# Order of work in causal and local attention: sums two sequences ahead, input turned and copies taken earlier in a slot

**Trace summary.** The page is one execution under the profiler, slowest core; times in us unless marked ns, Lnnn a source line. Parts: engine busy times, 40 slices in busy tenths (PEclk is TensorE's granted clock), DMA queues, the critical chain, the costliest instruction groups (busy, mean ns, idle before and its releaser), DMA issues. The chain is left out here.

```text
span 2267.1 us, 43092 instructions
## 1 busy us (share of the span) xinstructions
PE 1838.2 (81%) x11614; PEld 1239.9 (55%) x11615; DVE 1298.8 (57%) x3761; ACT 1115.8 (49%) x3629; POOL 978.4 (43%) x1371
## 2 busy tenths in 40 slices
PE   4665788888889598888889688788887888879991
PEld 2543455555544355555553366566665666658881
DVE  4775566666633366666643346555555555576675
ACT  3443466655652266556553255454454444544444
POOL 0001344444410244444440186666566665664432
PEclk8776899999999799999999899999999999999995
DMA  3004993000000000000000200000000000002213
GB/s 109 28 19 60 122 120 40 0 0 0 1 5 0 11 1 0 0 0 0 0 1 0 79 1 3 10 5 6 5 7 9 5 6 5 8 13 60 55 54 117
DMA packets 67469, 54.84 MB, mean 24 GB/s; under 512 B 6656, under 2 KB 61312, under 8 KB 66816
## 3 DMA queue, kind: packets, MB, share of 16 engines
q1 hardware_dynamic: 62976, 44.38, 12.0%
q0 software_dynamic: 4352, 8.95, 1.2%
HBM read 42.28 MB, written 28.48 MB: 31 GB/s over the span
## 5 line engine op out<-in xcount | busy, mean ns | idle before, releaser
L553 POOL TENSOR_TENSOR b_rot<-b_k_unit,b_tables 128x512 f32<-128x512 f32 x64 | 81.6, 1274 | 380.7 <-DVE b_k_unit L918 241.5
L632 PE MATMUL banks<-ident,b_rot 128*128 128x128 f32 x1024 | 148.8, 293 | 64.0 <-DVE b_rot L923 37.4
L808 ACT ACTIVATE b_prob<-banks,b_neg,b_q_scale 128x128 f32<-128x128 f32 x256 | 115.8, 452 | 120.8 <-DVE b_neg L954 120.8
L632 PEld LDWEIGHTS banks<-ident,b_rot 128*128 128x128 f32 x1024 | 118.1, 149 | 95.4 <-issue 55.0
L1670 DVE TENSOR_REDUCE c_neg<-banks 128x1 f32<-128x128 f32 x256 | 72.4, 283 | 168.6 <-PE banks L1401 153.7
L1314 POOL TENSOR_SCALAR c_prob<-c_prob,c_inv_sum 128x128 f32<-128x128 f32 x128 | 77.3, 604 | 168.4 <-DVE c_inv_sum L1676 168.3
L1553 ACT ACTIVATE c_prob<-banks,c_neg 128x128 f32<-128x128 f32 x128 | 46.8, 366 | 204.4 <-DVE c_neg L1671 204.4
L623 PE MATMUL banks<-b_wqkv,b_h 128*128 x256 | 125.7, 615 | 15.4 <-POOL b_h L548 8.6
L810 ACT ACTIVATE b_prob<-banks,b_neg,b_q_scale 128x192 f32<-128x192 f32 x256 | 128.8, 503 | 0.0
L1681 DVE COPY c_prob_t<-banks 128x384 f32<-128x384 f32 x128 | 71.2, 556 | 92.1 <-PE banks L1411 87.1
L799 ACT ACTIVATE b_prob_t<-banks 128x384 f32<-128x384 f32 x128 | 62.7, 490 | 120.5 <-PE banks L660 120.2
(11 more groups left out here) (354 smaller groups left out, 5374.5 us busy)
## 6 DMA issues: line engine op xcount, KB each, us to landing
expert_rows<-in_pad SPq DMA_DIRECT2D x8, 2064.0 KB, 47.2
d_x_row<-expert_rows SPq DMA_DIRECT2D x72, 64.5 KB, 1.9
d_w<-in_d_w SPq DMA_DIRECT2D x2, 2048.0 KB, 10.3
x_fea<-in_x_fea SPq DMA_DIRECT2D x16, 128.0 KB, 2.3
x_tok<-in_x SPq DMA_DIRECT2D x16, 128.0 KB, 2.3
out_x<-d_res SPq DMA_DIRECT2D x8, 256.0 KB, 2.3
b_wqkv<-in_b_wqkv SPq DMA_DIRECT2D x1, 1536.0 KB, 8.4
d_w<-in_c_w SPq DMA_DIRECT2D x1, 1536.0 KB, 11.8
```

The source lines that it names most:

```text
L553: nc.gpsimd.tensor_tensor(by_head(rot_k[j][:, 0, :]), by_head(k_unit[:, :]), table(l, 2, j), ALU.mult)
L632: last = mm(bank(b)[:, c * P:(c + 1) * P], src[:, w, c * P:(c + 1) * P], M.ident[:, :], is_transpose=True, start=(w == 0), stop=(w == 1))
L808: a(own_p[:, k, 0:P], bank(b)[:, 0:P], ACT.Exp, bias=own_n[:, k, 0:1], scale=q_scale[u][:, 0, 2 * p + k:2 * p + k + 1], accum_out=own_s[:, ...
```

**Timings so far.**

- time, median of 3 (lowest to highest): 2268.21 us (2266.06 to 2271.18)
- the profiled execution: its time, its span: 2268.99 us, 2267.1 us
- TensorE matmuls busy: 1838.2 us, 81%
- VectorE busy: 1298.8 us, 57%
- ScalarE busy: 1115.8 us, 49%
- GpSimd busy: 978.4 us, 43%
- mean granted TensorE clock: 0.927 of full speed

**Reference program.**

```python
# second sublayer, each layer
q = l2norm(q) * qs
k = l2norm(k) * ksc
q, k = rotary_xpos(q, k)
o = local_attention(q, k, v)          # softmax over a window of 64 and the one before
...
x = _layernorm(x + _L0_ffn_ref(x, ...))   # the sum is z, the result x2
# third sublayer
a = jnp.einsum('nhtd,nhsd->nhts', q, k) * scale
a = jnp.where(causal[None, None, :, :], -jnp.inf, a)
a = jax.nn.softmax(a, axis=3)
y = jnp.einsum('nhts,nhsd->nthd', a, v).reshape(n, t, -1)
return y @ w_o
...
x = _layernorm(x + _L1_attn_ref(x, ...))   # x3
```

**Change tried.** In causal attention GpSimd adds z of the sequence after the next in slot 4 (only the first sequence still adds the next one's z, in slot 0); TensorE turns x2 at the end of slot 2, not in the middle of slot 3; ScalarE copies the turned x2 (slot 3) and the turned x3 (slot 7) ahead of that slot's exponentials. In local attention VectorE copies the turned probabilities ahead of the sums of squares (slots 1 and 3). No instruction is added or removed.

```diff
--- before.py
+++ after.py
@@ -979,10 +979,10 @@
                 ahead = {1: (1, 1), 3: (2, 0)}.get(p)
                 if ahead and not coming(at, ahead[0]):
                     ahead = None
+                if exists(at, p, 2):
+                    take_turned(c - 2)
                 if ahead:
                     sums(l, s + ahead[0], ahead[1])
-                if exists(at, p, 2):
-                    take_turned(c - 2)
                 if p in (0, 2) and coming(at, 1):
                     take_rotated(1 - u, p // 2)
                 if p == 1 and exists(at, 0, 2 * PAIRS):
@@ -1258,6 +1258,7 @@
         bank = M.bank
         block = ctx.enter_context(nc.Block())
         nothing = lambda *a: None
+        nearly = lambda s: isinstance(s, int) and s >= SEQ - 2
 
         def before_start(eng, names):
             for name in names.split():
@@ -1316,9 +1317,11 @@
 
             def slot(s, u, p, first, last, older):
                 g = s * PAIRS + p
-                if p == 0 and not last:
+                if p == 0 and first:
                     sum_z(s + 1)
                 normalise(g, p)
+                if p == 4 and not nearly(s):
+                    sum_z(s + 2)
                 if p == 3 and not last:
                     keep_x2(s + 1, 1 - u)
                 if p == 6 and older:
@@ -1473,8 +1476,6 @@
                     weigh(s, g - 3, u, p - 3)
                 elif not first:
                     weigh(s - 1, g - 3, 1 - u, p - 3 + PAIRS)
-                if p == 3 and not last:
-                    turn_x2(s + 1, 1 - u)
                 if p == 4 and not first:
                     project_o(s - 1, 1 - u, 0, (S["logits_read"], C + s - 1) if last else (S["v_copied"], C + 4 * s + 5))
                 if p == 6 and not last:
@@ -1489,6 +1490,8 @@
                     turn_prob(g - 2, p - 2 + PAIRS)
                 if p == 0 and not last:
                     turn_z(s + 1, False)
+                if p == 2 and not last:
+                    turn_x2(s + 1, 1 - u)
                 if p == 3 and not last:
                     values(s + 1, 1 - u, 0)
                 if p == 4 and not first:
@@ -1580,15 +1583,15 @@
 
             def slot(s, u, p, first, last, older):
                 g = s * PAIRS + p
+                if p == 3 and not last:
+                    high(s + 1, 1 - u)
+                if p == 7 and not first:
+                    take_x3(s - 1)
                 exponentials(g, p)
                 if p > 2:
                     take_o(s, g - 3, u, p - 3)
                 elif not first:
                     take_o(s - 1, g - 3, 1 - u, p - 3 + PAIRS)
-                if p == 3 and not last:
-                    high(s + 1, 1 - u)
-                if p == 7 and not first:
-                    take_x3(s - 1)
                 if p == 6 and not last:
                     take_values(s + 1, 1 - u, 2)
                 if p == 7 and not last:
```

**Effect.** Faster: a run takes 6.3% less time than it did.

| | before | after |
|---|---|---|
| time, median of 4 | 2268.05 us | 2126.56 us (2121.39 to 2126.95) |
| ratio after to before, 95% interval | | 0.9365 [0.9351, 0.9379] |
| span of the profiled execution | 2267.1 us | 2124.8 us |
| TensorE matmuls busy | 1838.2 us, 81% | 1806.1 us, 85% |
| granted TensorE clock | 0.927 | 0.937 |

The account below looks back on a forecast made before the run. TensorE, working in fixed order, was taken to set the pace in causal attention. Terms -60 - 28 - 40 + 17 = -111, with some 7 us more from its clock, gave 2268 - 118 = 2150 us, range 2115 to 2195.

Parts of the forecast that it names:

- The wait for z: Causal attention: TensorE's 14 waits for the turn of z, 62.3 us, should all but go with z added earlier: -60 us.
- The clock: TensorE's clock should dip less without the long stalls: some 7 us more gained, a guess.
- The copies of x3 and x2: Causal attention: 70% of TensorE's 40.4 us of waits for ScalarE's copies goes, -28; the rest returns as waiting for normalised x2.
- Local attention: Output projection's 39.8 us wait for the copied turned probabilities goes, -40; later sums of squares cost +17 on VectorE's path.
- the +17: Local attention, slots with p = 3: sums start 0.56 us later on VectorE's path, 30 x 0.56 = +17 us.
- The way to the other side: GpSimd limits the causal stage, z's wait moves to normalised probabilities, 62 later sums reach the end: 2303 us; slower 0.04.

**Why the prediction was right in sign and range, and short in size.**

The prediction was 2150 us (2115 to 2195) for a measured 2126.56: a forecast gain of 118 us, a measured one of 141.5 us, ratio 0.9365 [0.9351, 0.9379].

**The main cause.** TensorE, in its fixed order, stood about 4.2 us in 12 of the 16 sequences of causal attention for a sum (z) that GpSimd could have added half a sequence earlier, and then ran 3 to 6 us at half clock. With the sum alone taken two sequences ahead the kernel took 2201.14 us, 69.7 us less than the kernel before in the same comparison: about half of the gain. The rest is the earlier turn of x2 and copies of x2 and x3 (34.3 us alone) and the copy ahead of the sums of squares in local attention (35.9 us alone). The three make 139.9 us and so add up to the whole, within the spread of the runs.

**The wait for z, predicted -60: the mechanism was right, the count too high.** The list gave 62.3 us in 14 waits. One of the 14, 9.95 us, stood at the head of the stage ahead of the first z, where this change moves nothing; it is 10.3 us after. The other 13 went, 52.4 us. With z alone moved, TensorE's idle time in the stage fell by 40.1 us, as the small waits for q and k (3.1 to 8.1 us), those ahead of the weighing of the values (3.8 to 8.4) and others grew behind it.

**The clock, guessed at 7 us: the step that was mis-sized most.** The prediction said that the clock should dip less without the long stalls, and gave it a guess. In the trace the 12 stalls of 4.1 to 4.3 us are each followed by a stretch at a granted clock of 0.50 (1.2 GHz): over the 6 us behind them the mean is 0.50 in six cases and 0.54 to 0.72 in the others, and in one of the slowest 28 matmuls took 5.8 us. TensorE's busy time in the causal stage was 563.37 us before and 540.61 after, and 536.49 with z alone moved: 23 to 27 us. That the stall itself is the cause was tried directly. With the sum of z behind the same sends as before, but 14 needless matmuls (3.46 us) put into each stall, the clock behind it stayed at 1.00 (2.4 GHz) and the kernel took 2246.15 us, 24.7 us less than before. So the waits that this order removes, 52.4 us in all, cost their own length and about half as much again. The Trainium skill, page "TensorE: Matmul & The Clock Gate", section "HAM oscillation — how this bites in real kernels", describes a kernel whose array falls back to half rate at every wait for data and pays for it on each round; this trace agrees for the 12 waits of 4.1 to 4.3 us, with a stretch at 0.50 behind each of them, while behind the one of 1.79 us the clock is 1.00.

**The copies of x3 and x2, predicted -28 (70% of 40.4): right, a little low.** The two waits fell from 21.1 and 19.3 us to none and 0.9, the one for x2 itself rose from 2.3 to 6.9 us, less than the 12 us that the prediction let return. Alone, this part gained 34.3 us. Before that run I held that the wait for z would swallow the gain from x3, as it comes later in the same sequence. It swallowed 8.4 of the 21.1 us: the wait for z grew only from 62.3 to 70.7 us. GpSimd's chain to z ran through TensorE's wait for x3 too: the inverses of the row sums stand on VectorE behind a copy of what TensorE turns behind that wait.

**Local attention, predicted -40 + 17 = -23: the gain was right, the cost was not.** The wait of the output projection for the copy fell from 39.8 to 1.6 us, and with the copy first in slot 1 alone (the sums are taken in slots 1 and 3) the kernel gained 36.1 us, as much as with both slots (35.9). Slot 3 did pay a price of about the size forecast, but not where the prediction put it, on VectorE's path. ScalarE takes the roots, which wait for the later sums, ahead of its copy of the values (L795), and TensorE waits 20.8 us for that copy, 28 times 0.7 us. In one sequence, before and then with slot 3 alone changed:

```profile
394.33 0.60 ACT L795 ACTIVATE b_v<-banks 128x512 f32<-128x512 f32 x1
394.36 0.69 DVE L932 COPY b_v<-banks 128x512 f32<-128x512 f32 x1 [0.31 <-PE banks L639]
```

```profile
395.12 0.68 DVE L932 COPY b_v<-banks 128x512 f32<-128x512 f32 x1
...
395.49 0.60 ACT L795 ACTIVATE b_v<-banks 128x512 f32<-128x512 f32 x1
```

Counted from the first matmul of the values (391.61 and 392.40), VectorE starts its copy of them at 2.75 us before and 2.72 us then, ScalarE its own at 2.72 and 3.09 us. The prediction's counts were also a little high: slot 3 takes sums 28 times, not 30, and both slots together 58 times, not 62, which lowers the +17 by 1 us and the 2303 us of the other side by 2 us. What the prediction left out is that slot 3 gains as well: the values' own wait of 12.9 us for the same copy goes, and that wait is listed short (0.47 us, where the work behind it starts 0.73 us earlier once it is gone). With slot 3 alone changed the kernel took 2269.15 us, 0.9993 [0.9984, 1.0002] of before: gain and cost cancel.

**The way to the other side** (GpSimd limits the causal stage, and the wait only moves to the normalised probabilities, 2303 us) did not come. That wait is 8.5 us after, 6.3 of it once in the first sequence, and 6.2 us before, 5.6 of it once in the first sequence.

The sum as it turned out, by the parts alone: -70 for z with its clock (predicted -67), -34 for x2 and x3 (-28), -36 for local attention (-23). That z comes so near is luck, two errors that cancel, 20 us too much wait removed and 20 too little clock.

**What to carry to other kernels.**

When an engine with a fixed order waits for a small operation of another engine, look for what stands ahead of that operation in the other engine's list, and move it there as early as its data allow; the order alone was worth 6% here. Price a long stall of TensorE by its length and by the stretch at half clock behind it, read from windows around several such stalls, as the stretch differs from one to the next. A listed wait is the idle time between records, so before a small one is used for a sum, take the distance between starts on both sides; and count out of a group the one wait at the head of a stage, which a new order doesn't reach.

**What the runs showed of the hardware that was not expected.**

The size of the clock's part: in this kernel, whose TensorE is otherwise busy, 12 stalls of 4.1 to 4.3 us cost 23 to 27 us of slower matmuls. And work that nobody needs can pay: groups of matmuls of 3.46 us each, put into these 12 stalls and the one of 1.79 us, made the kernel 24.7 us faster though z was added no earlier in GpSimd's list.

The shorter stalls of x2 and x3 (1.5 us at most) did nothing of the kind. The 6 us around the wait of 1.54 us for x3, which ends at 1509.1 us in the trace of the kernel before, run at 1.00 (window, its length, each engine's busy us, then the granted clock):

```profile
1505.00:1511.00 6.00, 4.42 (x33) 3.15 (x34) 2.21 (x8) 3.15 (x12) 4.99 (x6) 1.00 0.04 12
```

With x2 turned earlier and the copies of x2 and x3 taken earlier, and nothing else changed, these stalls went, which left the granted clock of the stage at 0.92 (0.93 before) and TensorE's busy time at 559.45 us (563.37 before). The waits for z were longer then (4.7 to 5.2 us for most), so this comparison alone would not settle it.

```profile
1278.00:1920.00 642.00, 559.45 (x4160) 404.43 (x4160) 373.00 (x1307) 324.67 (x1286) 430.67 (x598) 0.92 0.03 12
```
